# Weighting the values of two head groups together in a cross attention

### What does this kernel compute?

```python
x = x + _L0_xattn_ref(ctx_1024, _layernorm(x, axis=-1), mask_BxS2_bk0, ...)

def _L0_xattn_ref(x, latents, mask, g1, b1, g2, b2, Wq, Wkv, Wout):
    ...
    q = ln_lat @ Wq
    kv = jnp.concatenate([xn, ln_lat], axis=1) @ Wkv
    k, v = jnp.split(kv, 2, axis=-1)
    ...
    weight = jnp.einsum('bhld,bhnd->bhln', q * scale, k * scale)
    weight = jnp.where(full_mask[:, None, None, :], weight, neg)
    weight = jax.nn.softmax(weight.astype(jnp.float32), axis=-1).astype(q.dtype)
    out = jnp.einsum('bhln,bhnd->bhld', weight, v)
    ...
    return out @ Wout
```

### Which lines change?

Two calls of weigh_values move on TensorE. Group 2 of a batch is weighted in the next batch, directly ahead of group 3; group 0 directly ahead of group 1. Groups with odd numbers get a second buffer for their transposed weights (in a part of an existing buffer). In the last batch every group keeps its place and all use one buffer. The scores now wait for the copies of the transposed weights themselves, since their banks are shared and the weighting no longer stands between. The copies and the weighting take the buffer from pT_of.

```diff
-        pT = ph.sb("pT", [KT, 4, 4 * S])
+        pT_even = ph.sb("pT_even", [KT, 4, 4 * S])
+        pT_odd = spare_rows[0:KT].rearrange("p b d -> p (b d)")[:, 3 * KEYS:3 * KEYS + 16 * S].rearrange("p (a k) -> p a k", a=4)
...
+        def pT_of(j, last):
+            return pT_odd if j % 2 and not last else pT_even
...
             def score(b, j):
+                since(pe, pT_even_ready, (b * G + j - 1) * 2)
+                since(pe, pT_odd_ready, (b * G + j - 1) * 2)
...
                 project_q(1)
                 if not first:
-                    weigh_values(b - 1, 3)
+                    weigh_values(b - 1, 2, False)
+                    weigh_values(b - 1, 3, False)
 
                 score(b, 1)
...
                 project_v(1, 1)
-                weigh_values(b, 0)
+                if last:
+                    weigh_values(b, 0, last)
 
                 score(b, 2)
...
-                weigh_values(b, 1)
+                if not last:
+                    weigh_values(b, 0, last)
+                weigh_values(b, 1, last)
 
                 score(b, 3)
...
-                weigh_values(b, 2)
+                    weigh_values(b, 2, last)
             over_steps(pe, body, B)
             transpose_p(B - 1, 3, True, None)
-            weigh_values(B - 1, 3)
+            weigh_values(B - 1, 3, True)
```

More of the change, by code:

```diff
@@ L839, in mask_scores, with copy_pT @@
                                                    ALU.add, ALU.min, low[:, h:h + 1]).then_inc(masked_ready, 1)
-            def copy_pT(b, j):
+            def copy_pT(b, j, last):
                 for a in (1, 3):
                     dve.wait_ge(pT_done, b * H + 4 * j + a + 1)
-                    nc.vector.tensor_copy(pT[:, a, :], score_ps[0:KT, a, 0:4 * S]).then_inc(pT_odd_ready, 1)
+                    nc.vector.tensor_copy(pT_of(j, last)[:, a, :], score_ps[0:KT, a, 0:4 * S]).then_inc(pT_odd_ready, 1)
             def invert_totals(b, j):
@@ L888, in body @@
                         if not first:
-                            copy_pT(b - 1, G - 1)
+                            copy_pT(b - 1, G - 1, False)
                         split_keys(b, 2)
@@ L904, in body @@
                         split_keys(b, 5)
-                        copy_pT(b, 0)
+                        copy_pT(b, 0, last)
                         invert_totals(b, 1)
@@ L915, in body @@
                         split_keys(b, 7)
-                        copy_pT(b, 1)
+                        copy_pT(b, 1, last)
                         if not last:
@@ L929, in body @@
                             update(b - 1)
-                        copy_pT(b, 2)
+                        copy_pT(b, 2, last)
                         split_oT(b, 0)
@@ L943, in _ @@
             over_steps(dve, body, B)
-            copy_pT(B - 1, G - 1)
+            copy_pT(B - 1, G - 1, True)
             split_oT(B - 1, 1)
@@ L981, in exp, with copy_pT @@
                                      accum_out=total[:, h:h + 1]).then_inc(exp_ready, 1)
-            def copy_pT(b, j):
+            def copy_pT(b, j, last):
                 for a in (0, 2):
                     act.wait_ge(pT_done, b * H + 4 * j + a + 1)
-                    nc.scalar.activation(pT[:, a, :], score_ps[0:KT, a, 0:4 * S], ACT.Copy).then_inc(pT_even_ready, 1)
+                    nc.scalar.activation(pT_of(j, last)[:, a, :], score_ps[0:KT, a, 0:4 * S], ACT.Copy).then_inc(pT_even_ready, 1)
             def copy_oT(b, n):
@@ L1121, in transpose_p, with weigh_values @@
                     done.then_inc(pT_done, 1)
-            def weigh_values(b, j):
+            def weigh_values(b, j, last):
                 if j % 2 == 0:
@@ L1134, in weigh_values @@
                                                     v[:, t, (2 * i + a) * DH:(2 * i + a + 1) * DH],
-                                                    pT[:, 2 * (i % 2) + a, t * S:(t + 1) * S],
+                                                    pT_of(j, last)[:, 2 * (i % 2) + a, t * S:(t + 1) * S],
                                                     start=(t == 0), stop=(t == 3))
```

### Where does the old version spend its time?

One profiled execution on the slowest core, in us unless ns is written; L12 is line 12 of the kernel. 1 busy time (PEld: TensorE's weight loads), 2 busy tenths in 40 slices (PEclk: granted clock), 3 DMA queues, 4 the chain that ended last, 5 costly groups with the idle time before them and its releaser, 6 DMA issues. The chain is left out here.

```text
span 1674.8 us, 32375 instructions
## 1 busy us (share of the span) xinstructions
PE 1592.1 (95%) x11462; PEld 1313.5 (78%) x11462; DVE 1091.8 (65%) x2530; ACT 793.3 (47%) x2229; POOL 540.6 (32%) x589
## 2 busy tenths in 40 slices
PE   7999889999999999999999997999999899988998
PEld 6877667888888888888888876899988776755675
DVE  6566476666676666676666764455655478847796
ACT  2356345454454454454454442256512478753542
POOL 1022233433433333433333332444360033345100
PEclk9999999999999999999999998999999999998998
DMA  4100210000000000000002001576420000020000
GB/s 105 42 19 1 84 48 12 11 10 10 10 0 10 10 10 10 10 2 8 10 10 63 4 1 61 178 243 228 170 67 22 26 2 1 2 61 1 1 23 23
DMA packets 48807, 67.44 MB, mean 40 GB/s; under 512 B 11826, under 2 KB 42770, under 8 KB 46034
## 3 DMA queue, kind: packets, MB, share of 16 engines
q1 hardware_dynamic: 47186, 62.66, 11.6%
q0 software_dynamic: 1536, 3.67, 0.7%
HBM read 57.02 MB, written 9.31 MB: 40 GB/s over the span
## 5 line engine op out<-in xcount | busy, mean ns | idle before, releaser
L736 POOL TENSOR_TENSOR l0x_p_even<-l0x_p_even,l0x_inv 112x488 f32<-112x488 f32 x128 | 124.2, 1002 | 328.4 <-DVE l0x_inv L848 328.4
L980 ACT ACTIVATE l0x_p_even<-l0x_p_even,l0x_low 112x488 f32<-112x488 f32 x128 | 88.6, 694 | 146.8 <-DVE l0x_low L838 146.8
L825 DVE TENSOR_TENSOR l0x_kT_lo<-l0x_proj_ps,l0x_kT_hi 128x488 fp32r<-128x488 f32 x128 | 85.4, 667 | 91.4 <-ACT l0x_kT_hi L970 91.4
L736 POOL TENSOR_TENSOR l0f_x<-l0f_x,l0x_inv 112x488 f32<-112x488 f32 x90 | 88.3, 1008 | 110.5 <-DVE l0x_inv L848 110.5
L1095 PE MATMUL l0x_proj_ps<-l0x_wkv_hi,l0x_kvT_hi 128*122 128x512 f32 x256 | 107.1, 418 | 12.7 <-DVE l0x_kT_lo L825 7.0
L1133 PE MATMUL l0x_oT_ps<-l0x_pT,l0x_v 122*64 122x112 f32 x2048 | 113.8, 264 | 1.3 <-DVE l0x_pT L844 1.3
L1133 PEld LDWEIGHTS l0x_oT_ps<-l0x_pT,l0x_v 122*64 122x64 f32 x2048 | 100.0, 138 | 16.3 <-issue 11.0
L1086 PE MATMUL l0x_proj_ps<-l0x_kvT_hi,l0x_wkv_hi 128*128 128x488 f32 x256 | 104.5, 408 | 0.0
L980 ACT ACTIVATE l0f_x<-l0f_x,l0x_low 112x488 f32<-112x488 f32 x90 | 62.3, 693 | 85.8 <-DVE l0x_low L838 85.8
L970 ACT ACTIVATE l0x_kT_hi<-l0x_proj_ps 128x488 fp32r<-128x488 f32 x128 | 72.8, 568 | 60.4 <-PE l0x_proj_ps L1088 60.4
L1097 PE MATMUL l0x_proj_ps<-l0x_wkv_hi,l0x_kvT_lo 128*122 128x512 f32 x256 | 101.1, 395 | 0.0
(11 more groups left out here) (431 smaller groups left out, 4418.6 us busy)
## 6 DMA issues: line engine op xcount, KB each, us to landing
l0f_w<-in_l0f_w SPq DMA_DIRECT2D x21, 1024.0 KB, 4.5
l0x_c_rows<-in_ctx SPq DMA_DIRECT2D x16, 375.0 KB
l1x_gram_context<-in_ctx SPq DMA_DIRECT2D x10, 375.0 KB
sorted_x<-l0f_x SPq DMA_DIRECT2D x1, 2816.0 KB, 15.1
l0f_xs<-sorted_x SPq DMA_DIRECT2D x21, 128.0 KB, 2.3
sorted_y<-l0f_z SPq DMA_DIRECT2D x21, 128.0 KB, 2.7
l0f_w<-in_ctx SPq DMA_DIRECT2D x6, 375.0 KB
l0x_wkv<-in_l0x_wkv SPq DMA_DIRECT2D x2, 1024.0 KB, 9.2
```

The costliest lines, as they stand in the source:

```text
L736: nc.gpsimd.tensor_tensor(p_of(j, a, last), p_of(j, a, last), inv[:, j % 2, a:a + 1].broadcast_to([S, KEYS]), ALU.mult).then_inc(pn_ready, 1)
L825: nc.vector.tensor_tensor(kT_lo[:, i, :], proj_ps[:, K_BANK[i], 0:KEYS], kT_hi[:, i, :].bitcast(F32), ALU.subtract).then_inc(k_lo_ready, 1)
L980: nc.scalar.activation(p_of(j, a, last), p_of(j, a, last), ACT.Exp, scale=-1.0, bias=low[:, h:h + 1], accum_out=total[:, h:h + 1]).then_in ...
```

### What were the times without the change?

| | |
|---|---|
| time, median of 3 runs | 1677.31 us (1677.11 to 1678.58) |
| profiled execution: time, span | 1676.71 us, 1674.8 us |
| PE busy | 1592.1 us (95%) |
| DVE busy | 1091.8 us (65%) |
| ACT busy | 793.3 us (47%) |
| POOL busy | 540.6 us (32%) |
| granted TensorE clock, mean | 0.987 of full speed |
| matmuls of weigh_values (L1133) | 2048, 113.8 us busy, 264 ns each |

### Did it help?

The edit cost 1.2% of the run time.

The changed kernel takes 1697.51 us (median of 4 runs, 1696.97 to 1697.89) against 1677.32 us: it is slower, by a ratio of 1.0124 (95% interval 1.0112 to 1.0137), or 20.2 us. The granted TensorE clock is 0.987 of full speed in both profiled executions.

What follows compares the result with a forecast made beforehand. TensorE, almost always busy, waits once per batch for VectorE's chain, which hid group 0's weighting. Per batch +1.54 (group 0) and +1.54 - 1.68 (group 2) make +1.40 us, +21 us in fifteen batches: 1698 us, between 1691 and 1703.

Steps and rivals of the forecast that it cites:

- VectorE bounds the stretch from the end of project_v(1, 1) to project_v(1, 2): Cross-attention batch loop: VectorE's chain ends this stretch without needing weigh_values(b, 0), hidden under it; removing that weighting saves nothing there.
- the mask of group 2 does not move ahead with its score: On VectorE: score(b, 2) is issued earlier, but VectorE, normalising the next context until about 434.3 us, is not free earlier.
- group 0 costs its full time in its new place: Behind project_q(0), where TensorE sets the pace: the values of group 0, now uncovered, add +1.54 us per batch.
- moving group 2 is almost even: weigh_values(b - 1, 2) moves between two places that TensorE bounds, saving only a change of operands: +1.54 - 1.68 us per batch.
- The sum: Group 0's +1.54 us and group 2's +1.54 - 1.68 us: together +1.40 us per batch, +21 us in fifteen batches.
- TensorE's wait at project_v(1, 2): At the first value projection of the late pair, released by the last keys' split: grows from 0.37 to about 2 us.
- The strongest way to the other side: If mask_scores(b, 2) moved ahead with its score, covered time would return: about 1673 us; faster by over 0.2% had 0.04.
- The saving by weighting in pairs: On TensorE: one weighting takes 1.68 us by itself, 1.54 us as second of a pair; each pair saves 0.14 us.
- the change of operands that the prediction named: On TensorE: what moving weigh_values(b - 1, 2) between two TensorE-bound places was said to save, and nothing more.

### Why was the prediction right, and one step only in part?

The main cause: once per batch TensorE waits for a chain on VectorE and ScalarE, and the change took the weighting of group 0 out from under that wait and put it where TensorE itself is the limit. With this move alone the kernel took 1701.83 us, against 1676.45 us for the kernel before in the same series of runs; without it, but with the rest of the change, it took 1676.17 us.

- That VectorE bounds the stretch from the end of project_v(1, 1) to project_v(1, 2), the first of the two late value projections, so that taking work away from TensorE there gains nothing: right. The stretch took 8.94 us before and 8.93 us after. With group 0 weighted in its old place as well as in the new one, 480 more matmuls, the changed kernel took 1696.80 us (1697.51 us without them). The chain is not VectorE's alone: from the last mask to the last split of the keys VectorE itself waits twice for ScalarE, 0.94 and 0.48 us, while that takes exponentials and rounds keys.
- That the mask of group 2 does not move ahead with its score, because VectorE first normalises the next batch's context: right. The mask began 2.03 us after the score's start before the change and 3.71 us after it. With that normalisation put ahead of the copy of values that it had stood behind, the changed kernel took 1687.69 us, about 10 us less.
- That group 0 costs its full time in its new place, behind project_q(0), the next batch's first projection of queries, +1.54 us per batch: right. The stretch from project_v(1, 2) to the scores of group 3 took 1.53 us more.
- That moving group 2 is almost even, +1.54 us in one place and -1.68 us in the other: right, +1.54 and -1.69 us were measured. This move alone left the time at 1676.17 us, within the measurement's uncertainty of no change (0.9983 to 1.0002).
- The sum: 1.40 us per batch was forecast, 1.37 us was read from the trace, and 15 batches of it are 20.6 us where 20.2 us were measured. 1698 us was forecast, 1697.51 us was measured.
- That TensorE's wait at project_v(1, 2) would grow from 0.37 us to about 2 us: the loss is right, the place only in part. That wait reads 0.50 us. The loss is spread over earlier instructions that wait for the same chain: 0.67 us between the transposes of the weights, which wait for one mask per head, 0.58 us of idle time among the transposes of the next context, and smaller pieces. TensorE, arriving early, stopped at the first thing that was not ready and then at each later one, not at the last alone.
- The strongest way to the other side, 1673 us if the mask of group 2 had moved ahead with its score: its condition did not arise, as the mask came 3.71 us after the score. The saving by weighting in pairs that it counted on is real but small: a pair takes 3.22 us up to the next score (424.04 to 427.26 us in the trace of the change), two single ones 2 x 1.68 = 3.36 us.

On that saving, the Trainium skill ("TensorEngine Tiling (Array Packing)", section "Key Properties") says that a change of the tiling mode drains TensorE. The trace shows 0.14 us less for a pair, which leaves out one change between the shapes of the weighting and of its neighbours; that a drain causes it, or the change of operands that the prediction named, no run shows.

### What carries over to other kernels?

Before work is moved on the busiest engine, ask for each place what ends that stretch: in this kernel a stretch that another engine ended held 1.68 us of work for nothing, and a short wait at its end (0.37 us) gave it away. Taken out of it, the work gained nothing there and was paid in full, 1.53 us, where the busiest engine itself was the limit. To test whether work that was moved had been covered, leave it in the old place as well as in the new one: if the time stays, it was free there. Doubling it in the old place before the move asks something else, namely whether the short wait has room for the same work again.

### What was not expected of the hardware?

The same VectorE instruction, a normalisation of 112 x 256 values, took 0.40 us in the whole change and 1.09 us when, with the whole change kept, VectorE did it ahead of its copy of the values. What differs is GpSimd. Its timeline in the whole change, and then with the normalisation first:

```profile
435.29 2.96 POOL L740 TENSOR_TENSOR l0f_x<-l0f_x,l0x_inv 112x488 f32<-112x488 f32 x3 [6.22 <-DVE l0x_inv L852]
438.22 1.05 POOL L740 TENSOR_TENSOR l0x_p_last<-l0x_p_last,l0x_inv 112x488 f32<-112x488 f32 x1
```

```profile
435.38 3.02 POOL L740 TENSOR_TENSOR l0f_x<-l0f_x,l0x_inv 112x488 f32<-112x488 f32 x3 [6.23 <-DVE l0x_inv L852]
438.36 1.04 POOL L740 TENSOR_TENSOR l0x_p_last<-l0x_p_last,l0x_inv 112x488 f32<-112x488 f32 x1
```

In the whole change the instruction starts at 439.33 us, after GpSimd has ended at 439.27 us; in the other kernel it starts at 437.46 us, while GpSimd works until 439.40 us. GpSimd's own four instructions take about 4.0 us either way. VectorE's mask, which reads PSUM, shows no such growth: it takes 0.65 us in both kernels, though it begins beside GpSimd in one and after it in the other.

The three normalisations of context rows just before it, 125 x 256 values each, show the same inside one kernel. With the normalisation first, their shortest, median and longest times are these (ns):

```profile
L785 DVE TENSOR_SCALAR l0x_c_rows<-l0x_c_rows,l0x_c_mv,l0x_c_rstd x45: 382/1087/1118, 233.6 to 943.1; 125x256 f32<-125x256 f32 x45
```

The first one of each batch starts before GpSimd does (435.12 us against 435.38 us here) and takes 0.38 to 0.39 us; the other two run beside GpSimd and take 1.08 us or more. In the kernel before, and in the whole change, all three run beside GpSimd (0.73 to 1.09 us, median 1.08 us). So the chain that covered the weighting of group 0 is itself longer where VectorE and GpSimd work at the same time, which the prediction had not counted on and its sum did not need. The Trainium skill ("SBUF — State Buffer", section "Who interferes with whom") names one pair of SBUF ports as the place where VectorE, in a two-port mode, and GpSimd get in each other's way. The durations agree with that; that the ports are the cause, no run here isolated.
